# A gated feed-forward block on one core: one more weight tile folded on the vector engine, one router event instead of two, and a new order of the loads

## The chip, the cores and the metric

The kernel runs on one core of a Trainium2 chip. The metric is the device time of one execution in microseconds (us); the value before is the median of three runs. The engines are named as in the profile: PE is TensorE (PEld its weight loads), DVE is VectorE, ACT is ScalarE, POOL is GpSimd, SP is SyncE, which here only issues DMAs and waits.

## The reference

x is (2, 1024, 256). A quaternion layer turns the four channel quarters of x into each other by one 4x4 matrix per lane, built from `cond_256` and `q_right`, and scales by a gate. The FFT, the constant gate and the inverse FFT of the reference cancel to that scale. Expert 7 of a mixture then runs on all tokens, and its output is weighed by its softmax probability:

```python
x_rotated = hamilton(q_left_n, hamilton(x * gate, q_right_conj))
probs = softmax(x_rotated @ Wr.T)                 # 8 experts
h = gelu(x_rotated @ W1[7] + b1[7], approximate=False)   # 256 -> 1024
y = (h @ W2[7] + b2[7]) * probs[:, 7:8]                  # 1024 -> 256
out = x + y
```

## The kernel before, in words

**Rotation in the weights.** The rotation is linear, so it is folded into W1 and the router instead of being applied to x. The matrix R (P x P, L492) holds it for PE: `fold(i)` (L774) multiplies R with a piece of W1 in full fp32, into PSUM. The last two of the eight W1 tiles take another way: the four quaternion components of each W1 row are loaded into each quadrant of 32 partitions (L307 to L309), and DVE adds them, weighed by `column_M` (computed on POOL, L351 to L364), in `sum_last_w1` (L560 to L571).

**Precision.** Every operand is split in a high part of type fp32r and a low part (value minus high). A W1 piece is done when ACT has written `w1_hi` and DVE `w1_lo` (`w1_lo_ready` counts the pieces). A product is three fp32r matmuls: high by high, high by low, low by high.

**Blocks.** The 2048 tokens are four blocks of 512. x comes as squares (`x_sq`: 256-byte runs), which DVE turns by 32x32 transposes into `xT` (`turn_x`, L588). For each block and each of the eight F tiles (f), `first_product(b, f)` (L829) makes `pre` (six matmuls of 512 columns), ACT makes `h_hi` and `h_all` by two Gelu passes (`gelu`, L421), DVE makes `h_lo` (`low_hidden`, L595), and `turned_product(b, f)` (L848) adds W2 times h into two PSUM banks (six matmuls), two F tiles behind. The last block uses `second_product` with tokens as rows.

**Order on PE.** `first_fold`, `turn_first_x`, `fold(1)`, `opening` (which holds `fold(2)` in its middle), and then for each block f = 0 to 7. After f = 4 of blocks 0 and 2 stands `router(b // 2)` (L780): 32 matmul instructions with 32-column tiles that give the logits of two blocks.

**Order on DVE** in block 0 is written out by hand (L693 on): `split_w2(0)`, low_hidden 0, `split_w1(2)`, low_hidden 1, `split_w2(1)`, low_hidden 2, `turn_x(1)`, low_hidden 3, `sum_last_w1`, low_hidden 4, `last_w1_low`, `split_w2(2)`, `logits_of(0)`, low_hidden 5, `split_x`, `split_w2(3)`, low_hidden 6 and 7. `first_product(0, f)` waits for `w1_lo_ready` of f // 2, so f = 6 waits for `last_w1_low`.

**Probabilities.** After the router DVE transposes the logits and takes the maximum, POOL subtracts and raises e to the power (L368, L373), DVE sums, inverts and multiplies (`probability`), and SP spreads the result over the quadrants (`spread_prob`).

**Order on SP**, one queue: quats, x_first, half of block 0's squares, W1 tiles 4 and 5, W2 pieces 0 and 1, block 1's squares, the column quaternions, `w1_last` (four loads of 256 KB), W2 pieces 2 and 3, the other half of block 0's squares, b2, block 2's squares; then `spread_prob(0)`, a wait, and behind it block 3's squares and `x_last`.

Of the kernel before, what the change touches and what calls it, by code (L numbers as in the profile page):

```python
# [7 lines left out]
F32 = mybir.dt.float32  # L8
# [30 lines left out]
def adaln_ffn(nc, x, small, columns, W1_first, W1_rest, W2, b2, out):  # L39
# [3 lines left out]
    F = CHUNK * (1 + W1_rest.shape[0])  # L43
# [16 lines left out]
    N_CHUNKS = F // CHUNK  # L60
    W2_TILES = 2
    assert C == KC * P == CHUNK and KC == 2 and FT == 2 * N_CHUNKS and N_CHUNKS == 4
# [12 lines left out]
    with ExitStack() as ctx:  # L75
# [40 lines left out]
        w1_rest = sb("w1_rest", [P, N_CHUNKS - 2, KC, CHUNK])  # L116

        w1_last = sb("w1_last", [P, 4, KC, CHUNK])
# [13 lines left out]
        xT = [sb(f"xT{i}", [P, KC, BLOCK]) for i in range(2)]  # L132
# [6 lines left out]
        logits_wide = sb("logits_wide", [P, 2 * TT, SQ])  # L139
        logits = logits_wide[:, :, 0:NE]  # L140
        logit_max = sb("logit_max", [P, 2 * TT])
        shifted = sb("shifted", [P, 2 * TT, NE])
        e_const = sb("e_const", [P, 1])
        exps = [sb(f"exps{i}", [P, TT, NE]) for i in range(2)]
# [6 lines left out]
        y_sq = sb("y_sq", [P, SQUARES, LANES])  # L151
# [18 lines left out]
        logitsT = lT_bank[:, 0:2 * P].rearrange("p (j t) -> p j t", j=2 * TT)  # L170
# [4 lines left out]
        fold_banks = [None] + [bank[:, :].rearrange("p (k f) -> p k f", k=KC) for bank in (acc[3], lT_bank)]  # L175
# [5 lines left out]
        w1_loaded = [None] + [sem(f"w1_loaded{i}") for i in range(1, N_CHUNKS)]  # L181
# [4 lines left out]
        column_M_ready = sem("column_M_ready")  # L186
        w1_last_added = sem("w1_last_added")
# [61 lines left out]
        def chunk(i):  # L249
            return slice(i * CHUNK, (i + 1) * CHUNK)  # L250
# [21 lines left out]
        def _(sp):  # L272
# [24 lines left out]
            sp.dma_start(w1_rest[:, 1, :, :], W1_rest[1]).then_inc(w1_loaded[2], 16)  # L297
# [4 lines left out]

            load_w2(0)
# [12 lines left out]
            spread_prob(0)  # L316
            load_squares(3)
            sp.dma_start(x_last[:, :, :], x_blocks[LAST]).then_inc(last_x_loaded, 16)
            for b in range(LAST):
                if b > 0:  # L320
                    spread_prob(b)
# [14 lines left out]
        def _(pool):  # L336
# [29 lines left out]
            for pair in range(N_BLOCKS // 2):  # L366
                pool.wait_ge(max_ready, pair + 1)
                nc.gpsimd.tensor_tensor(shifted[:, :, :], logits,  # L368
                                        logit_max[:, :].unsqueeze(2).to_broadcast([P, 2 * TT, NE]),
                                        ALU.subtract).then_inc(shifted_ready, 1)  # L370
                pool.wait_ge(shifted_ready, pair + 1)
                for i in range(2):
                    nc.gpsimd.tensor_tensor(exps[i][:, :, :], e_const[:, :].unsqueeze(2).to_broadcast([P, TT, NE]),  # L373
                                            shifted[:, i * TT:(i + 1) * TT, :], ALU.pow).then_inc(exps_ready, 1)

        @block.scalar
        def _(act):
# [3 lines left out]
            act.dma_start(w1_rest[:, 0, :, :], W1_rest[0]).then_inc(w1_loaded[1], 16)  # L381
            nc.scalar.activation(gelu_scratch[:, :], warm[:, :], ACT.Gelu)

            def split_x(b, k):

                act.wait_ge(x_turned, turned(b - 1) + k + 1)
                nc.scalar.activation(xT_hi[b % 2][:, k, :], xT[b % 2][:, k, :], ACT.Copy,
# [27 lines left out]

            def last_w1_high():
                act.wait_ge(w1_last_added, 4 * KC)
                nc.scalar.activation(w1_hi[:, :, chunk(3)], w1_last_sum[:, :, :], ACT.Copy).then_inc(w1_hi_ready, 1)
# [36 lines left out]
            for b in range(N_BLOCKS):  # L455
                for f in range(FT):
# [5 lines left out]
                    if f == 4 and b < LAST:  # L462
                        for k in range(KC):
                            split_x(b + 1, k)
                        if b == 0:
                            last_w1_high()
# [4 lines left out]
        def _(dve):  # L471
# [50 lines left out]
            def split_x(b, k):  # L522
                dve.wait_ge(xT_hi_ready, KC * (b - 1) + k + 1)
                nc.vector.scalar_tensor_tensor(  # L524
                    out=xT_lo[b % 2][:, k, :], in0=xT[b % 2][:, k, :], scalar=scale[:, k:k + 1],
# [34 lines left out]
            def sum_last_w1():  # L560

                dve.wait_ge(column_M_ready, 1)
                dve.wait_ge(w1_loaded[3], 16 * QUADS)
                for k in range(KC):
                    nc.vector.tensor_scalar(w1_last_sum[:, k, :], w1_last[:, 0, k, :], column_M[:, k, 0:1], None,
                                            ALU.mult).then_inc(w1_last_added, 1)
                for o in range(1, 4):
                    for k in range(KC):
                        dve.wait_ge(w1_last_added, KC * (o - 1) + k + 1)
                        nc.vector.scalar_tensor_tensor(  # L570
                            out=w1_last_sum[:, k, :], in0=w1_last[:, o, k, :], scalar=column_M[:, k, o:o + 1],  # L571
                            in1=w1_last_sum[:, k, :], op0=ALU.mult, op1=ALU.add).then_inc(w1_last_added, 1)

            def last_w1_low():
                dve.wait_ge(w1_hi_ready, 3)
                nc.vector.tensor_tensor(w1_lo[:, :, chunk(3)], w1_last_sum[:, :, :], w1_hi[:, :, chunk(3)].bitcast(F32),
                                        ALU.subtract).then_inc(w1_lo_ready, 1)
# [9 lines left out]
            def turn_x(b):  # L587
                dve.wait_ge(x_sq_loaded[b], 16 * QUADS)  # L588
                for k in range(KC):

                    nc.vector.transpose(xT[b % 2][:, k, :].rearrange("p (j t s) -> p j s t", j=TT, s=QUADS),  # L591
# [10 lines left out]
            def logits_of(pair):  # L602
                dve.wait_ge(logitsT_done, pair + 1)
                nc.vector.transpose(logits_wide[:, :, :], logitsT).then_inc(logits_turned, 1)
                dve.wait_ge(logits_turned, pair + 1)
                nc.vector.tensor_reduce(logit_max[:, :], logits, AX.X, ALU.max).then_inc(max_ready, 1)  # L606

            def probability(b):
                dve.wait_ge(exps_ready, b + 1)
                nc.vector.tensor_reduce(exp_sum[:, :], exps[b % 2][:, :, :], AX.X, ALU.add).then_inc(sum_ready, 1)  # L610
# [3 lines left out]
                nc.vector.tensor_tensor(prob[b][:, :], exps[b % 2][:, :, NE - 1], inv_sum[:, :], ALU.mult).then_inc(prob_ready, 1)  # L614
                dve.wait_ge(prob_ready, b + 1)

            def turn_sums(b, k):
                dve.wait_ge(yT_ready, KC * b + k + 1)
                if b > 0:

                    dve.wait_ge(weighed_ready, b)
# [3 lines left out]
                for h in range(n_parts):  # L625
                    tokens = slice(h * BLOCK // n_parts, (h + 1) * BLOCK // n_parts)
                    rows = slice(h * SQUARES // n_parts, (h + 1) * SQUARES // n_parts)
                    last = nc.vector.transpose(y_sq[:, rows, k::KC].rearrange("p (s j) c -> p j s c", j=j),  # L628
# [3 lines left out]
            def weigh(b):  # L632
# [4 lines left out]
                nc.vector.tensor_tensor(weighed[:, :, :], y_sq[:, :, :],  # L637
# [55 lines left out]
            split_w2(0)  # L693
            for b in range(N_BLOCKS):
                low_hidden(b, 0)
                if b == 0:
                    split_w1(2)
# [3 lines left out]
                if b == 0:  # L701
                    split_w2(1)
# [290 lines left out]
```

## Time and profile before

| what | value |
|---|---|
| median of 3 runs | 103.41 us (103.25 to 103.62) |
| the profiled execution, its own time | 103.47 us |
| its span, first to last instruction | 101.4 us |
| PE busy | 97.7 us (96%), 516 matmul instructions |
| DVE busy | 67.2 us (66%) |
| ACT busy | 53.8 us (53%) |
| POOL busy | 28.0 us (28%) |
| DMA | 8.17 MB, 17808 of 20246 packets under 512 B |

The page divides the span in 40 slices of 2.54 us; a digit is a busy share in tenths. The chain of waits follows the work that ended last back to the start. Lines of a timeline give start and length in us, the engine, the line of the kernel, and in brackets how long the engine had been idle before and what released it.

### The profile page before, as it was taken

The page shows a single profiled execution, that of the slowest core. Times are in us where ns is not written, and L with a number is a line of the kernel's source. Part 1 is how long each engine was busy: PE and PEld are TensorE (multiplying, and loading weights), DVE is VectorE, ACT ScalarE, POOL GpSimd, SP SyncE. Part 2 cuts the span into 40 slices and gives each one's busy share as a digit, 9 for nine tenths or more (in the row PEclk, how much of TensorE's full clock was granted, in tenths as well). Part 3 has the DMA queues.
Part 4 walks back from the last instruction along what each step waited for, and adds up shares of the span by engine and source line. Part 5 has one row for each costly group of instructions (what it writes and reads, how often), then busy time and mean ns, then how long its engine had stood idle before and what let it go on. Part 6 is the DMA issues. An engine that isn't in the chain of part 4 may idle for free.

```text
span 101.4 us, 1451 instructions
## 1 busy us (share of the span) xinstructions
PE 97.7 (96%) x516; PEld 81.5 (80%) x516; DVE 67.2 (66%) x131; ACT 53.8 (53%) x89; POOL 28.0 (28%) x21
## 2 busy tenths in 40 slices
PE   6999999999999999999999999999999999999990
PEld 7679888778888888888888888788888888888980
DVE  1579689999940789486623695466922666599551
ACT  1467695854434955774408944854408944453600
POOL 3300054001999950000000000089998000000000
PEclk9999999999999999999999999999999999999999
DMA  2999999991000000129334100000054000007105
GB/s 65 311 246 250 209 221 214 222 187 25 0 0 0 0 6 1 5 54 211 150 84 99 26 1 0 6 0 0 0 119 90 1 0 0 6 5 176 26 20 187
DMA packets 20246, 8.17 MB, mean 81 GB/s; under 512 B 17808, under 2 KB 18704, under 8 KB 20240
## 3 DMA queue, kind: packets, MB, share of 16 engines
q1 hardware_dynamic: 19520, 7.30, 34.6%
q10 hardware_dynamic: 720, 0.79, 2.4%
q8 instruction: 4, 0.07, 0.3%
q14 instruction: 2, 0.02, 0.1%
HBM read 5.97 MB, written 2.10 MB: 80 GB/s over the span
## 4 chain that ended last, share of the span: by engine, by line
PE 93%; DMA 2%; DVE 2%; DVEq 0%; issue 0%
PE pre L842 41%; PE acc L865 21%; PE acc L869 11%; PE acc L879 4%; PE acc L887 4%; PE pre L806 3%; PE acc L761 2%; PE lT_bank L795 2%; DMA quats<-in_small 2%; PE acc L883 1%; PE acc L881 1%; DVE y L666 1%; PE acc L777 1%; PE lT_bank L777 1%; DVEq L75 0%; PE acc L771 0%
## 5 line engine op out<-in xcount | busy, mean ns | idle before, releaser
L430 ACT ACTIVATE h_hi<-pre,quats 128x512 fp32r<-128x512 f32 x32 | 22.1, 690 | 36.1 <-PE pre L842 33.9
L599 DVE TENSOR_TENSOR h_lo<-h_all,h_hi 128x512 fp32r<-128x512 f32 x32 | 22.0, 688 | 25.7 <-ACT h_all L432 25.7
L865 PE MATMUL acc<-h_hi,w_parts 128*128 128x512 f32 x96 | 25.7, 389 | 0.0
L842 PE MATMUL pre<-xT_hi,w_hi 128*128 128x512 f32 x60 | 23.6, 394 | 0.0
L842 PE MATMUL pre<-xT_lo,w_hi 128*128 128x512 f32 x60 | 23.4, 391 | 0.0
L373 POOL TENSOR_TENSOR exps<-e_const,shifted 128x32 f32<-128x32 f32 x4 | 22.3, 5580 | 0.2
L432 ACT ACTIVATE h_all<-pre,quats 128x512 f32<-128x512 f32 x32 | 21.9, 684 | 0.0
L865 PEld LDWEIGHTS acc<-h_hi,w_parts 128*128 128x128 f32 x96 | 18.0, 188 | 3.7
L842 PE MATMUL pre<-xT_hi,w_lo 128*128 128x512 f32 x60 | 18.5, 390 | 0.0
L869 PE MATMUL acc<-h_lo,w_parts 128*128 128x512 f32 x48 | 14.8, 389 | 0.0
L842 PEld LDWEIGHTS pre<-xT_hi,w_hi 128*128 128x128 f32 x60 | 11.3, 188 | 2.6 <-issue 0.4
L842 PEld LDWEIGHTS pre<-xT_hi,w_lo 128*128 128x128 f32 x60 | 11.3, 188 | 2.4
L842 PEld LDWEIGHTS pre<-xT_lo,w_hi 128*128 128x128 f32 x60 | 11.3, 188 | 2.1
L368 POOL TENSOR_TENSOR shifted<-logits_wide,logit_max 128x64 f32<-128x64 f32 x2 | 1.4, 702 | 38.0 <-DVE logit_max L606 38.0
L869 PEld LDWEIGHTS acc<-h_lo,w_parts 128*128 128x128 f32 x48 | 9.0, 188 | 1.9
L628 DVE STREAM_TRANSPOSE y_sq<-yT 128x256 f32<-128x256 f32 (+1 forms) x8 | 6.8, 868 | 0.3
L887 PE MATMUL acc<-w_parts,h_lo 128*128 128x256 f32 x32 | 6.1, 282 | 0.0
L591 DVE STREAM_TRANSPOSE xT<-x_sq 128x512 f32<-128x512 f32 x6 | 6.0, 1082 | 0.0
L887 PEld LDWEIGHTS acc<-w_parts,h_lo 128*128 128x128 f32 x32 | 5.1, 190 | 0.4
L879 PE MATMUL acc<-w_parts,h_hi 128*128 128x512 f32 x20 | 5.4, 390 | 0.0
L524 DVE SCALAR_TENSOR_TENSOR xT_lo<-xT,scale,xT_hi 128x512 fp32r<-128x512 f32 x6 | 4.3, 757 | 0.0
L879 PEld LDWEIGHTS acc<-w_parts,h_hi 128*128 128x128 f32 x20 | 3.7, 188 | 0.7
(87 smaller groups left out, 87.6 us busy)
## 6 DMA issues: line engine op xcount, KB each, us to landing
x_sq<-in_x SPq DMA_DIRECT2D x12, 128.0 KB, 4.5
w<-in_W SPq DMA_DIRECT2D x4, 256.0 KB, 6.4
w_last<-in_W_rest SPq DMA_DIRECT2D x4, 256.0 KB, 5.6
out<-out_sq SPq DMA_DIRECT2D x8, 128.0 KB, 2.7
x_sq<-in_x SPq DMA_DIRECT2D x8, 64.0 KB, 5.3
x_last<-in_x SPq DMA_DIRECT2D x1, 512.0 KB, 3.9
out<-out_sq SPq DMA_DIRECT2D x8, 64.0 KB, 2.2
w_first<-in_W_first ACTq DMA_DIRECT2D x2, 132.0 KB, 2.8
```

What stands on the lines that cost most here:

```text
L373: nc.gpsimd.tensor_tensor(exps[i][:, :, :], e_const[:, :].unsqueeze(2).to_broadcast([P, TT, NE]), shifted[:, i * TT:(i + 1) * TT, :], ALU. ...
L430: nc.scalar.activation(h_hi[:, s, :], pre_bank(b, f)[:, :], ACT.Gelu, bias=b1_cols[:, f:f + 1]).then_inc(h_hi_ready, 1)
L432: nc.scalar.activation(h_all[:, s, :], pre_bank(b, f)[:, :], ACT.Gelu, bias=b1_cols[:, f:f + 1]).then_inc(h_ready, 1)
L524: nc.vector.scalar_tensor_tensor(out=xT_lo[b % 2][:, k, :], in0=xT[b % 2][:, k, :], scalar=scale[:, k:k + 1], in1=xT_hi[b % 2][:, k, :].bi ...
L591: nc.vector.transpose(xT[b % 2][:, k, :].rearrange("p (j t s) -> p j s t", j=TT, s=QUADS), x_sq[b][:, :, k::KC].rearrange("p (s j) c -> p ...
L599: nc.vector.tensor_tensor(h_lo[:, s, :], h_all[:, s, :], h_hi[:, s, :].bitcast(F32), ALU.subtract).then_inc(h_lo_ready, 1)
L628: last = nc.vector.transpose(y_sq[:, rows, k::KC].rearrange("p (s j) c -> p j s c", j=j), yT[:, k, tokens].rearrange("p (j t s) -> p j s t ...
L842: last = nc.tensor.matmul(bank[:, :], w[:, k, cols], part_of_x[:, k, :], start=(n == 0), stop=(n == len(steps) - 1))
L865: nc.tensor.matmul(sums(b, k), w2_parts[:, f, i, k * P:(k + 1) * P], h_hi[:, s, :], start=(f == 0 and i == 0), stop=False)
L869: last = nc.tensor.matmul(sums(b, k), w2_parts[:, f, 0, k * P:(k + 1) * P], h_lo[:, s, :], start=False, stop=(f == FT - 1))
L879: nc.tensor.matmul(acc[j][:, :], rows, w2_parts[:, f, :, :], start=(f == 0), stop=False)
L887: return nc.tensor.matmul(acc_high[j], h_lo[:, f % SLOTS, j * P:(j + 1) * P], w2_parts[:, f, 0, :], start=False, stop=(f in (SINGLE - 1, F ...
```

## The change

- W1's tiles 4 and 5 were one piece for PE. Tile 4 stays with PE (`fold(2)`, 128 columns instead of 256). Tile 5 becomes `w1_late`: component rows in each quadrant, added by DVE as the last two are.
- DVE's sums are cut in halves (components 0 and 1, then 2 and 3) and set between other work of block 0.
- One `router()` for all four blocks, after f = 5 of block 1. Transpose, maximum and subtraction are done once for four blocks. `turn_x(1)` moves behind `last_w1_low`; `turn_x(3)` moves from block 2 to block 1.
- SP: the column quaternions move ahead of W2, block 1's squares behind both component loads and W2 piece 2; block 3's squares and `x_last` no longer stand behind `spread_prob(0)`.
- Results of blocks 0 to 2 are weighed and stored later; `xT` and `exps` have a buffer for each block, `y_sq` two.

```diff
+    PIECES = [(0, 2), (2, 4), (4, 5), (5, 6), (6, 8)]
+    LATE_W1 = 3
+    LAST_W1 = 4
...
+            sp.dma_start(column_quats[:, :], columns).then_inc(columns_loaded, 16)
             load_w2(0)
+            load_components(w1_late, W1_late, w1_loaded[LATE_W1])
             load_w2(1)
+            load_components(w1_last, W1_last, w1_loaded[LAST_W1])
+            load_w2(2)
             load_squares(1)
-            sp.dma_start(column_quats[:, :], columns).then_inc(columns_loaded, 16)
-            by_component = W1_rest[N_CHUNKS - 2].rearrange("(o l) k f -> l o (k f)", o=4)
-            for q in range(QUADS):
-                sp.dma_start(w1_last[q * SQ:(q + 1) * SQ, :, :, :].rearrange("l o k f -> l o (k f)"),
-                             by_component).then_inc(w1_loaded[3], 16)
-            load_w2(2)
             load_w2(3)
             load_first_squares(0)
...
             load_squares(2)
-            spread_prob(0)
             load_squares(3)
             sp.dma_start(x_last[:, :, :], x_blocks[LAST]).then_inc(last_x_loaded, 16)
+            spread_prob(0)
...
+            def late_w1_high():                       # ACT, after gelu(0, 1)
+                act.wait_ge(w1_late_added, 4 * KC)
...
+            def add_components(piece, total, half, added):
+                for o in (0, 1) if half == 0 else (2, 3):
+                    for k in range(KC):
+                        if o == 0:
+                            nc.vector.tensor_scalar(total[:, k, :], piece[:, 0, k, :], column_M[:, k, 0:1], None,
+                                                    ALU.mult).then_inc(added, 1)
+                        else:
+                            dve.wait_ge(added, KC * (o - 1) + k + 1)
+                            nc.vector.scalar_tensor_tensor(
+                                out=total[:, k, :], in0=piece[:, o, k, :], scalar=column_M[:, k, o:o + 1],
+                                in1=total[:, k, :], op0=ALU.mult, op1=ALU.add).then_inc(added, 1)
...
             split_w2(0)
+            sum_late_w1(0)
             for b in range(N_BLOCKS):
                 low_hidden(b, 0)
                 if b == 0:
+                    sum_late_w1(1)
                     split_w1(2)
...
                 low_hidden(b, 1)
                 if b == 0:
                     split_w2(1)
+                    late_w1_low()
...
                 low_hidden(b, 2)
+                if b == 0:
+                    sum_last_w1(0)
+                if b == 1:
+                    turn_x(2)
+                if b == 2:
+                    probability(1)
+                if b == LAST:
+                    weigh(2)
                 low_hidden(b, 3)
                 if b == 0:
-                    sum_last_w1()
+                    sum_last_w1(1)
+                    split_w2(2)
+                if b == 1:
+                    turn_x(LAST)
+                if b == 2:
+                    weigh(0)
...
                 low_hidden(b, 4)
                 if b == 0:
                     last_w1_low()
-                    split_w2(2)
-                if b % 2 == 0:
-                    logits_of(b // 2)
-                if b == 0:
+                    turn_x(1)
                     low_hidden(b, 5)
...
+                if b == 1:
+                    all_logits()
...
             def first_product(b, f):
-                if b == 0 and f % 2 == 0:
-                    pe.wait_ge(w1_lo_ready, f // 2)
+                if b == 0:
+                    pe.wait_ge(w1_lo_ready, max(i for i, (first, _) in enumerate(PIECES) if first <= f))
...
-                    if b % 2 == 0 and f == 4:
-                        router(b // 2)
+                    if b == 1 and f == 5:
+                        router()
```

## Rows read from the trace of the kernel before

**Rows 1.** The page: the chain that ended last, by engine.

```profile
PE 93%; DMA 2%; DVE 2%; DVEq 0%; issue 0%
```

**Rows 2.** The chain in order of time: start, length, engine, tile, line.

```profile
5.96 0.36 PE acc L771 x2
6.32 0.22 PE pre L771 x2
...
8.59 0.86 PE lT_bank L777 x4
...
19.55 1.01 PE lT_bank L795 x32
20.56 1.58 PE pre L842 x6
...
23.51 1.36 PE pre L842 x6
```

**Rows 3.** The timeline of all engines: PE and PEld in block 0.

```profile
13.27 0.41 PEld L869 LDWEIGHTS acc<-h_lo,w_parts 128*128 128x128 f32 x2
...
19.48 0.81 PEld L795 LDWEIGHTS lT_bank<-xT,wr_wide 128*32 128x32 f32 x32 [0.35 <-issue]
...
23.34 0.39 PE L842 MATMUL pre<-xT_hi,w_hi 128*128 128x512 f32 x1
```

**Rows 4.** The timeline of DVE in block 0.

```profile
10.59 0.69 DVE L584 TENSOR_TENSOR w_parts<-w,w_parts 128x512 fp32r<-128x512 f32 x1
12.22 0.69 DVE L599 TENSOR_TENSOR h_lo<-h_all,h_hi 128x512 fp32r<-128x512 f32 x1 [0.94 <-ACT h_all L432]
12.83 0.69 DVE L557 TENSOR_TENSOR w_lo<-lT_bank,w_hi 128x512 fp32r<-128x512 f32 x1
...
14.47 0.44 DVE L582 CAST w_parts<-w 128x512 fp32r<-128x512 f32 x1
14.94 0.69 DVE L584 TENSOR_TENSOR w_parts<-w,w_parts 128x512 fp32r<-128x512 f32 x1
...
18.76 0.62 DVE L565 TENSOR_SCALAR w_last_sum<-w_last,column_M 128x256 f32<-128x256 f32 x2
19.29 2.46 DVE L570 SCALAR_TENSOR_TENSOR w_last_sum<-w_last,column_M,w_last_sum 128x256 f32<-128x256 f32 x6
21.67 0.69 DVE L599 TENSOR_TENSOR h_lo<-h_all,h_hi 128x512 fp32r<-128x512 f32 x1
22.46 0.69 DVE L576 TENSOR_TENSOR w_lo<-w_last_sum,w_hi 128x512 fp32r<-128x512 f32 x1
```

**Rows 5.** The same timeline: other forms on DVE.

```profile
6.41 0.42 DVE L548 TENSOR_TENSOR w_lo<-acc,w_hi 128x256 fp32r<-128x256 f32 x1 [0.38 <-ACT w_hi L409]
6.78 1.10 DVE L541 STREAM_TRANSPOSE xT<-x_sq 128x256 f32<-128x256 f32 x2
...
25.34 1.45 DVE L524 SCALAR_TENSOR_TENSOR xT_lo<-xT,scale,xT_hi 128x512 fp32r<-128x512 f32 x2
```

**Rows 6.** The timeline of SP's queue: the issue of W2's first two pieces.

```profile
4.99 0.91 SPq L301 DMA_DIRECT2D w<-in_W  x2
```

**Rows 7.** The tile w_last: its four issues (ns, first and last start), and time to landing.

```profile
L309 SPq DMA_DIRECT2D w_last<-in_W_rest x4: 427/432/432, 9.7 to 11.1; - x4
...
DMA to landing us min/median/max: 4.5/5.6/7.5
```

**Rows 8.** Windows of 2 us: busy by engine, PEclk, DMA share, GB/s (the last column).

```profile
10.00:12.00 2.00, 2.00 (x16) 1.87 (x15) 1.25 (x4) 1.08 (x2) 0.00 (x0) 1.00 1.23 205
...
16.00:18.00 2.00, 2.00 (x10) 1.68 (x9) 2.00 (x3) 0.77 (x2) 0.31 (x1) 1.00 1.05 221
```

**Rows 9.** The timeline of POOL: the column matrix and the first powers.

```profile
13.66 0.25 POOL L351 TENSOR_TENSOR column_signed<-column_quats 128x32 f32<-128x32 f32 x1 [8.54 <-DMA column_quats<-in_columns]
...
15.78 0.53 POOL L364 TENSOR_TENSOR column_M<-column_pairs 128x8 f32<-128x8 f32 x1
...
25.66 11.14 POOL L373 TENSOR_TENSOR exps<-e_const,shifted 128x32 f32<-128x32 f32 x2
```

More of the change, by code:

```diff
@@ L36, in rotation_terms, with adaln_ffn @@
     return component, sign
-def adaln_ffn(nc, x, small, columns, W1_first, W1_rest, W2, b2, out):
+def adaln_ffn(nc, x, small, columns, W1_first, W1_second, W1_mid, W1_late, W1_last, W2, b2, out):
     n_batch, n_seq, C = x.shape
@@ L131, in adaln_ffn @@
         x_sq = [sb(f"x_sq{b}", [P, SQUARES, LANES]) for b in range(N_BLOCKS)]
-        xT = [sb(f"xT{i}", [P, KC, BLOCK]) for i in range(2)]
+        xT = [sb(f"xT{b}", [P, KC, BLOCK]) for b in range(N_BLOCKS)]
         xT_hi = [sb(f"xT_hi{i}", [P, KC, BLOCK], F32R) for i in range(2)]
@@ L150, in adaln_ffn @@
         yT = sb("yT", [P, KC, BLOCK])
-        y_sq = sb("y_sq", [P, SQUARES, LANES])
+        y_sq = [sb(f"y_sq{i}", [P, SQUARES, LANES]) for i in range(2)]
         weighed = sb("weighed", [P, SQUARES, LANES])
@@ L174, in adaln_ffn @@
         wr_ps = [bank[:, CHUNK:CHUNK + NE] for bank in acc[:KC]]
[L175 removed]
+        fold_banks = [None, acc[3][:, :].rearrange("p (k f) -> p k f", k=KC),
+                      lT_bank[:, 0:KC * P].rearrange("p (k f) -> p k f", k=KC)]
         q_loaded = sem("q_loaded")
@@ L180, in adaln_ffn @@
         w1_first_loaded = [sem(f"w1_first_loaded{k}") for k in range(KC)]
-        w1_loaded = [None] + [sem(f"w1_loaded{i}") for i in range(1, N_CHUNKS)]
+        w1_loaded = [None] + [sem(f"w1_loaded{i}") for i in range(1, len(PIECES))]
         columns_loaded = sem("columns_loaded")
@@ L365, in _ @@
                                     ALU.add).then_inc(column_M_ready, 1)
[L366 to L374, printed above, removed]
+            pool.wait_ge(max_ready, 1)
+            nc.gpsimd.tensor_tensor(shifted[:, :, :], logits,
+                                    logit_max[:, :].unsqueeze(2).to_broadcast([P, N_BLOCKS * TT, NE]),
+                                    ALU.subtract).then_inc(shifted_ready, 1)
+            pool.wait_ge(shifted_ready, 1)
+            for b in range(N_BLOCKS):
+                nc.gpsimd.tensor_tensor(exps[b][:, :, :], e_const[:, :].unsqueeze(2).to_broadcast([P, TT, NE]),
+                                        shifted[:, b * TT:(b + 1) * TT, :], ALU.pow).then_inc(exps_ready, 1)
         @block.scalar
@@ new lines, in sum_late_w1, with sum_last_w1, late_w1_low @@
+            def sum_late_w1(half):
+                if half == 0:
+                    dve.wait_ge(column_M_ready, 1)
+                    dve.wait_ge(w1_loaded[LATE_W1], 16 * QUADS)
+                add_components(w1_late, w1_late_sum, half, w1_late_added)
+            def sum_last_w1(half):
+                if half == 0:
+                    dve.wait_ge(w1_loaded[LAST_W1], 16 * QUADS)
+                add_components(w1_last, w1_last_sum, half, w1_last_added)
+            def late_w1_low():
+                dve.wait_ge(w1_hi_ready, LATE_W1)
+                nc.vector.tensor_tensor(w1_lo[:, :, chunk(LATE_W1)], w1_late_sum[:, :, :],
+                                        w1_hi[:, :, chunk(LATE_W1)].bitcast(F32), ALU.subtract).then_inc(w1_lo_ready, 1)
@@ L627, in turn_sums @@
                     rows = slice(h * SQUARES // n_parts, (h + 1) * SQUARES // n_parts)
-                    last = nc.vector.transpose(y_sq[:, rows, k::KC].rearrange("p (s j) c -> p j s c", j=j),
+                    last = nc.vector.transpose(y_sq[b % 2][:, rows, k::KC].rearrange("p (s j) c -> p j s c", j=j),
                                                yT[:, k, tokens].rearrange("p (j t s) -> p j s t", j=j, s=QUADS))
@@ L775, in fold, with router @@
                 pe.wait_ge(w1_loaded[i], 16)
+                piece = [None, w1_second, w1_mid][i]
                 for k in range(KC):
-                    nc.tensor.matmul(fold_banks[i][:, k, :], R[:, 4 * k:4 * k + 4, :], w1_rest[:, i - 1, k, :],
+                    nc.tensor.matmul(fold_banks[i][:, k, :], R[:, 4 * k:4 * k + 4, :], piece[:, k, :],
                                      start=True, stop=True).then_inc(folded, 1)
-            def router(pair):
-                if pair == 0:
-                    pe.wait_ge(wr_ready, KC)
-                    pe.wait_ge(xT_copied, KC)
-                    pe.wait_ge(w1_lo_ready, 2)
-                else:
-                    pe.wait_ge(logits_turned, pair)
-                pe.wait_ge(x_turned, turned(2 * pair + 1))
-                for i in range(2):
+            def router():
+                pe.wait_ge(wr_ready, KC)
+                pe.wait_ge(xT_copied, KC)
+                pe.wait_ge(w1_lo_ready, 2)
+                pe.wait_ge(x_turned, turned(LAST))
+                for i in range(N_BLOCKS):
                     tokens = xT[i][:, :, :].rearrange("p k (j s t) -> p k s j t", j=TT, s=QUADS)
```

122 lines of the change are left out of this document (61 added, 61 removed).

## The prediction, made before the changed kernel was run

> **What bounds the kernel now.** I read the chain of waits first: PE holds 93% of it [rows 1], and its pieces in order of time follow each other on PE without a gap from the first fold to the last product. So before the change no other engine is late, and only two things can move the time: work taken off PE, or a gap newly opened on it. Then I read the timelines of PE and DVE together around the pieces of W1, because there the reserve is thin: the low part of the last W1 piece ended at 22.46 + 0.69 = 23.15 us, and the first matmul that needs it started at 23.34 [rows 3, 4]. DVE reached that point late because its sums of the last piece began at 18.76 [rows 4], and the last of the four loads that they need, issued at 11.1, took up to 7.5 us, so it landed at about 18.6 [rows 7]. Chain, DVE and DMA meet at this place of block 0; the rest of the trace has DVE reserve.
>
> **What leaves PE.** (1) The fold in the middle of the opening takes 0.86 us for 256 columns [rows 2]; with 128 columns half of it, 0.43, goes. Two transposes of 128 columns took 0.22 in the chain, 0.11 each [rows 2], so four such instructions cost 0.44, the same. (2) A router event costs 1.01 us plus what it adds to the product behind it, 1.58 against the usual 1.36 [rows 2]: 1.23, twice 2.46. One event of 64 instructions costs one event and the stream of 32 more. That stream is between 0.81 (the span of the 32 weight loads [rows 3]) and 1.01 (all of the chain's piece), so the event is 2.04 to 2.24; I take 2.1, as the weight loads span only the stream itself. Saving 0.36. If PE stays the bound everywhere, the sum is -0.43 - 0.36 = -0.79 us.
>
> **When PE would arrive.** First product 6 of block 0 is the one that needs the last piece. Before, it began its first matmul at 23.34 [rows 3]. The fold's 0.43 and the first router's 1.23 stood ahead of it, so PE would now be there at 21.68. The router's 2.1 comes back later, in block 1, and block 2's 1.23 is gone.
>
> **When DVE can be done.** I go by starts, since instructions overlap a little: 0.61 for a 512-element subtraction (12.22 to 12.83), 0.47 for a cast (14.47 to 14.94), 0.53 for two scalings of 256, and (21.67 - 19.29) / 6 = 0.40 for one multiply-add of 256 [rows 4]; 0.37 for a subtraction of 256, and about 0.69 for a multiply-add of 512 (1.45 less the overlap, halved) [rows 5]. For 128 elements no row exists. A multiply-add of 128 lies between half of 0.40 and 0.40; by the step from 512 to 256 (0.29 for 256 elements) it is 0.40 - 0.145 = 0.25. A scaling of 128 lies between 0.13 and 0.265; I take 0.20.
>
> DVE is free at 10.59 + 0.61 = 11.20 [rows 4]. Then, in the new order: first half of the late sum 2 x 0.20 + 2 x 0.25 = 0.90; low_hidden 0, 0.61; second half 4 x 0.25 = 1.00; low part of tile 4, 0.37; low_hidden 1, 0.61; W2 piece 1, 0.47 + 0.61 = 1.08; late low part 0.37; low_hidden 2, 0.61. Together 5.55: DVE stands before the last sum at 16.75. Behind it: 0.53 + 2 x 0.40 = 1.33, low_hidden 3 0.61, second half 4 x 0.40 = 1.59, W2 piece 2 1.08, low_hidden 4 0.61, and the low part itself 0.69: 5.91. So the piece is done 5.91 after T, the start of the last sum. The matmul follows a release after between 0 and the 0.19 that it stood behind before; I take 0.1.
>
> With T at 16.75 the product starts at 22.76, already 1.1 us after PE is there. The new late tile (1.90 of sums and 0.37) fills DVE's idle time, 0.94 before low_hidden 0 [rows 4], and more. What used to stand behind `last_w1_low`, namely W2 piece 2 (1.08), now stands ahead of it, which outweighs much of the gain from moving `turn_x(1)` back.
>
> **T itself.** The last sum also needs its four loads, 1 MB in all. Counted in SP's and ACT's order, 3394 KB had to pass up to their end before; now 3266 KB, since tile 4 is 128 KB shorter, and the late tile's 512 KB stand where block 1's squares stood. The DMA engines are busy throughout (their share is at or over 1), at 221 GB/s in the stretch of these loads and 205 where the squares passed [rows 8]. So 128 KB give 0.6 us, and the exchange of 512 KB at 205 for 221 GB/s gives 0.2 to 0.3. The landing moves from 18.6 to 17.7. It can't be had earlier by issuing: SP issued them at 9.7 to 11.1 and they waited 4.5 to 7.5 us in the queues [rows 7]. So T is 17.7, and the bounds are 16.75 (the loads are no limit) and 18.6 (nothing gained).
>
> The Trainium skill ("DMA: Bandwidth & Descriptors", Specifications) puts the smallest transfer for line rate at 512 B; the squares are runs of 256 B, the late tile's 1 KB. The rows differ by only 8%; by the rule the exchange would give more and T would come nearer to its lower bound.
>
> The column matrix is no limit: its load takes the slot of 4.99 [rows 6]; even with the minimum of 4.5 to land it is there at 9.5, and POOL's steps take 15.78 + 0.53 - 13.66 = 2.65 [rows 9], so 12.15 at the latest and, with a queue that is shorter then, 11 to 11.5. The late tile itself, issued about 6 to 8, lands at 11 to 12. Each may hold low_hidden 0 by up to 0.9 us; its result is wanted at 13.27 - 0.43 = 12.84 [rows 3] and would be there at 11.20 + 0.90 + 0.69 = 12.79. A small PE gap can open here, but it costs nothing in the sum: DVE has 17.7 - 16.75 = 0.95 to spare before T, and PE has a larger gap ahead at product 6.
>
> **The sum.** Product 6 starts at 17.7 + 5.91 + 0.1 = 23.71 against 23.34: +0.37. Behind it stand 2.1 of router instead of 1.23: +0.87. Total +1.24. A gap of about 2.0 us (21.68 to 23.71) opens on PE.
>
> Behind product 6 I see nothing late. `turn_x(1)` follows at once and block 1's squares have landed by about 22. The two splits, W2 piece 3 and low_hidden 5 and 6 end 6.3 us after the low part starts, and PE wants low_hidden 6 about 7.0 after it. The powers: two took 11.14 [rows 9], four take 22.3 from about 50 us on, ready at 55.7, 61.2, 66.8 and 72.4; DVE asks for them at about 53.9, 62, 68 and 73. Only the first blocks it, 1.8 us, and the next low part is made at 57.2. The stores have several us. So the moved weighing and the second `y_sq` are costed at nothing; DVE's reserve of over 2 us in blocks 1 to 3 covers them.
>
> The profiled execution took 103.47 for a span of 101.4; what lies around the span I leave as it is. It is 0.06 above the median, so from the median: 103.41 + 1.24 = 104.65, given as 104.6.
>
> **The rivals.**
> A. PE stays the bound: 103.41 - 0.79 = 102.6. For it: PE's chain is unbroken now, and the saved 0.79 is real work. Against it: the low part would have to be done by 21.6, which needs T at 15.7, a microsecond before DVE can be there by the sum of durations, and two before the loads. It needs several of my intervals to be a tenth too long. 13%.
> B. The loads land before DVE needs them, T = 16.75: +1.24 - 0.95 = +0.29, so 103.7. For it: only one rate is behind my landing. 20%.
> C. The loads land no earlier than before, because the late tile's smaller runs or the longer queue eat the 128 KB: T = 18.6, +2.14, so 105.5. 12%.
> D. PE's clock falls in or behind the new gap. At 5.96 two transposes took 0.36, at 6.32 two like them 0.22 [rows 2]: PE starts at its lower level and reaches the upper one about there. If it fell to 1.2 GHz behind a gap of 2 us, up to the 6 us that passed at the lower level at the start could run at half speed again, costing up to 3.0 on top of the forecast: up to 107.6. Against it: the gap is one, and short. 5%.
>
> The Trainium skill ("TensorE: Matmul & The Clock Gate", Part 1) says that idle time brings PE back to its throttled state; no row of this trace shows such a fall.
>
> **How the numbers follow.** The forecast, T between 17.2 and 18.2, is 103.41 + 0.74 to + 1.74: 104.15 to 105.15, 50%. About 0.3% (0.3 us) is what a measurement of this kernel can tell from no change: 103.1 to 103.7. A gives faster, 0.13. B lies on the upper border of "same": some two thirds of it, 0.14. The rest is slower, 0.73. The range leaves out A and the far ends of C and D: 103.4 to 105.6.
>
> **What would show it.** Right: a PE gap of 1 to 2.5 us before first product 6 of block 0, released by DVE's `w_lo` of the last piece; the last sum starting at 17.2 to 18.2 behind a DMA wait; the router as one piece of 1.7 to 2.0 in block 1; the fold of tile 4 at about 0.43. Wrong: no gap there (A), a DVE without any wait up to the last sum (B), a start at 18.6 or later (C), or matmuls of 512 columns at twice their length behind the gap (D).

## The result and the profile after

The changed kernel is slower: 104.88 us in the median of 6 executions against 103.26 for the kernel before in the same runs, a ratio of 1.0139 with a 95% interval of 1.0072 to 1.0206, that is 0.7 to 2.1 us. (A ratio leaves out the executions that count as slow, here the one of 105.64, so it is not the quotient of the medians.) Forecast were 104.6 and +1.24. The executions of the changed kernel lie further apart than those of the other (104.07 to 105.64 against 102.75 to 103.62); the profiled one took 105.44, with a span of 103.5, so it stands above the middle. The spread turns out to be part of the answer (experiment 5).

The page of the profile after: busy time by engine, and the slices of PE and of the granted clock.

```profile
span 103.5 us, 1462 instructions
...
PE 97.2 (94%) x516; PEld 81.1 (78%) x516; DVE 68.9 (67%) x138; ACT 54.2 (52%) x90; POOL 25.4 (25%) x20
...
PE   7898999976999999999999999999999999999980
...
PEclk9999999999999999999999999999999999999999
```

PE has 0.5 us less to do than before and the span is 2.1 us longer. The digits 7 and 6 in slices 9 and 10 are the place: a gap on PE near 22 to 24 us. Before, the chain was PE's for 93% [rows 1]; now the page's line on the chain reads:

```profile
PE 73%; DMA 8%; SPq 8%; DVE 7%; issue 1%; DVEq 0%
```

The chain in order of time names what it runs through: the last load of W1's last piece, then only DVE, then PE.

```profile
9.74 8.55 DMA w_last<-in_W_last
18.32 0.62 DVE w_last_sum L583 x2
18.94 0.79 DVE w_last_sum L587 x2
19.73 0.60 DVE h_lo L632
20.34 1.58 DVE w_last_sum L587 x4
...
23.59 0.61 DVE w_lo L609
24.20 0.04 issue
24.24 1.65 PE pre L885 x6
...
46.29 1.89 PE lT_bank L837 x64
48.18 1.58 PE pre L885 x6
```

After 24.24 it is PE alone to its last product, as before. So the whole difference arises at first product 6 of block 0 and at the router. The timelines of DVE and PE (brackets: idle time before, and its releaser) answer to [rows 3] and [rows 4]:

```profile
11.94 0.48 DVE L583 TENSOR_SCALAR w_late_sum<-w_late,column_M 128x128 f32<-128x128 f32 x2 [0.30 <-DMA w_late<-in_W_late]
12.34 0.61 DVE L587 SCALAR_TENSOR_TENSOR w_late_sum<-w_late,column_M,w_late_sum 128x128 f32<-128x128 f32 x2
12.87 0.68 DVE L632 TENSOR_TENSOR h_lo<-h_all,h_hi 128x512 fp32r<-128x512 f32 x1
...
16.85 0.68 DVE L632 TENSOR_TENSOR h_lo<-h_all,h_hi 128x512 fp32r<-128x512 f32 x1
18.32 0.62 DVE L583 TENSOR_SCALAR w_last_sum<-w_last,column_M 128x256 f32<-128x256 f32 x2 [0.79 <-DMA w_last<-in_W_last]
...
23.50 0.68 DVE L609 TENSOR_TENSOR w_lo<-w_last_sum,w_hi 128x512 fp32r<-128x512 f32 x1
```

```profile
13.61 0.73 PE L912 MATMUL acc<-h_lo,w_parts 128*128 128x512 f32 x2 [0.23 <-DVE h_lo L632]
...
21.90 0.61 PE L912 MATMUL acc<-h_lo,w_parts 128*128 128x512 f32 x2
24.24 0.50 PE L885 MATMUL pre<-xT_hi,w_hi 128*128 128x512 f32 x1 [1.73 <-DVE w_lo L609]
```

DVE reaches the last sum behind low_hidden 2, waits 0.79 for the load, and has the low part ready at 24.18; PE starts product 6 at 24.24, having stood for 1.73. Before, the same matmul began at 23.34 [rows 3].

From the two spans the account is: product 6 starts 0.90 later. Its first matmul has no predecessor to overlap with, so the piece lasts 1.65 in the chain, of which 0.12 is not there in a flow of matmuls (24.24 + 1.65 = 25.89, against 23.51 + 1.36 = 24.87 before [rows 2]: 1.02 later). The router piece and its after-effect cost 1.89 + 1.58 - 1.36 = 2.11, where block 2's 1.23 stood: +0.88. Together 1.90; PE's last product ends at 99.85, before at 97.95.

### The profile page after: what moved, and what is told of

It is laid out like the page before. It is cut to its first block, busy times and chain, and to the rows that moved or that the text cites. A ratio compares the mean times of both kernels' runs of the same rounds, so it can differ in the third digit from the quotient of the medians.

```text
span 103.5 us, 1462 instructions
## 1 busy us (share of the span) xinstructions
PE 97.2 (94%) x516; PEld 81.1 (78%) x516; DVE 68.9 (67%) x138; ACT 54.2 (52%) x90; POOL 25.4 (25%) x20
## 4 chain that ended last, share of the span: by engine, by line
PE 73%; DMA 8%; SPq 8%; DVE 7%; issue 1%; DVEq 0%
PE pre L885 35%; PE acc L908 18%; PE acc L912 9%; DMA w_last<-in_W_last 8%; PE acc L922 4%; PE acc L930 3%; SPq L314 3%; SPq L286 2%; DVE w_last_sum L587 2%; PE lT_bank L837 2%; DVE h_lo L632 1%; PE acc L926 1%; PE acc L924 1%; DVE y L699 1%; SPq L309 1%
## 5 line engine op out<-in xcount | busy, mean ns | idle before, releaser
L398 ACT ACTIVATE xT_hi<-xT,scale 128x512 fp32r<-128x512 f32 x6 | 4.1, 721 | 1.7 <-DVE xT L624 1.7
L682 DVE TENSOR_TENSOR out_sq<-weighed,x_sq 128x1024 f32<-128x1024 f32 x3 | 3.7, 1223 | 1.8 <-DMA out<-out_sq 1.8
```

The source lines that it names most:

```text
L398: nc.scalar.activation(xT_hi[b % 2][:, k, :], xT[b][:, k, :], ACT.Copy, scale=scale[:, k:k + 1]).then_inc(xT_hi_ready, 1)
```

## The experiments

Two theories went to the chip. M: the last low part of W1 ends a chain on DVE that begins at T, the start of the last sum, and PE stands still for it; T is the later of DVE's own arrival and the landing of the last load. R: the time goes with the loads, by contention and late landings, and DVE's order costs nothing. Times of one job are compared with the kernel before in the same job (103.43 in the first, 103.47 in the second, 103.46 in the third).

**1. W2 piece 2 behind the last low part.**

```diff
                     sum_last_w1(1)
-                    split_w2(2)
...
                     last_w1_low()
+                    split_w2(2)
```

> The changed kernel with one edit: W2 piece 2 is split behind the last low part, not ahead of it. Theory M (the last low part of W1 ends a chain on DVE from the start of the last sum, and PE stands still for it): 1.08 us leave the chain, but ACT's high part (end of the sums plus about 0.7) is then the next to be waited for, so product 6 starts 0.9 to 1.1 us earlier; 103.9 to 104.0 for 104.9. The gap ahead of it falls from 2.2 to about 1.2. Theory R (the time goes with the loads: DMA contention and late landings, DVE's order costs nothing): no change, 104.9.

Measured: 103.83, ratio 1.0052 (1.0011 to 1.0092). The profiled execution had T at 16.84 and the low part at 21.13, 4.29 behind T; in the changed kernel it was 23.50 - 18.32 = 5.18. So 0.89 left the chain, and DVE next waited for ACT's high part (done at 21.10), as theory M has it. R, by which DVE's order costs nothing, is out in that form; what late loads add is read in experiment 5. But the waits of PE in this profile show what came in its place:

```profile
PEld acc L908 <- DVE w_parts L617: 0.6, 1, 0.6
PEld pre L885 <- DVE w_lo L609: 0.5, 1, 0.5
```

W2's piece 3 is split from 27.04 to 27.73, and PE, which could have gone on at 27.45, went on at 27.78: DVE's queue of block 0 is late as a whole, not at one point.

**2. The last piece without its loads.**

```diff
-            load_components(w1_last, W1_last, w1_loaded[LAST_W1])
...
-                add_components(w1_last, w1_last_sum, half, w1_last_added)
+                add_components(w1_late, w1_last_sum, half, w1_last_added, twice=True)
```

> The changed kernel without the four loads of W1's last piece (1 MB); the last sum reads the late piece's rows twice over instead, in the same eight instructions of 256 columns, so the outputs of tiles 6 and 7 are not the reference's. Theory M: the last sum starts when DVE is there, 17.1 to 17.5 in place of 18.3; product 6 is 0.8 to 1.2 us earlier and the time 103.7 to 104.1; the gap does not close, since DVE's own sum of durations still puts the low part behind PE's arrival at about 22. Theory R: the gap closes to nothing and the time falls by 2 us or more, to 102.9.

Measured: 104.24, ratio 1.0080 (1.0046 to 1.0114); T 16.78, product 6 at 22.69, PE's wait 0.8. The gap stays, where R had it close: with no load to wait for DVE is still 0.8 us behind PE, as M says. M's sizes missed somewhat: T is earlier than the 17.1 to 17.5 expected, and the time above the 103.7 to 104.1. The ten executions spread from 103.99 to 104.91, so part of the spread is there without the last load. The 1 MB of loads left out gives back only what T gives back: the end on PE is again T + 81.52 (experiment 5), so in this profile no contention stands beside it.

**3. Tile 5 back in PE's fold.** `PIECES = [(0, 2), (2, 4), (4, 6), (6, 8)]`, `w1_late` and all that belongs to it dropped.

> The changed kernel with tile 5 back in PE's fold (256 columns), all else kept: one router event, the new order of the loads and of DVE. Theory M: DVE loses 1.9 of sums and 0.37 ahead of the last sum, the loads 384 KB net, so the last sum starts near 16.4; PE has 0.43 more to fold. Product 6 starts near 22.5 instead of 24.2, and its wait is 0 to 0.3: 103.1 to 103.3, level with the kernel before, in which the fold's 0.43 is the same and the router's 0.35 is saved. If it is the moved loads or the one event that cost: 104.5 or more.

Measured: 103.37, ratio 0.9979 (0.9939 to 1.0019): level. T was 16.25, product 6 at 22.17, PE's weight load waited 0.3 for it. So the late tile is what makes the change slow; the one router event and the new order of SP and DVE together cost nothing that these times show. They don't gain the router's 0.36 either: from the start of the fold of this piece to PE's last product it is 89.36 here (8.42 to 97.78) and 89.52 before (8.43 to 97.95). The other 0.2 is lost where product 6 waits.

**4. The router as two events in block 1.**

```diff
-                    if b == 1 and f == 5:
-                        router()
+                    if b == 1 and f in (4, 5):
+                        router(f - 4)
```

> The changed kernel with its router as two events, behind f = 4 and f = 5 of block 1, half the matmuls in each; nothing else moves. By the working behind the prediction each event has about 0.4 us of its own beside its stream: +0.35, 105.2. Rival: the start of an event is hidden, only the stream counts: no change.

Measured: 105.12 in the median of four that range from 104.38 to 106.36, too wide for 0.35 us. The profile, of the slowest of the four, shows the event's own cost. Its chain shows the two events, 1.01 each with 1.58 behind them, the form of before, in place of 1.89 and 1.58:

```profile
44.21 1.01 PE lT_bank L837 x32
45.22 1.58 PE pre L886 x6
...
48.16 1.01 PE lT_bank L837 x32
49.17 1.58 PE pre L886 x6
```

Two events are 2.46, one is 2.11: 0.35. In this profile T was 18.96, and PE's last product ended at 100.85, which is T + 81.89; experiment 5 shows that without the second event it is T + 81.52.

**5. The changed kernel again.**

> The changed kernel once more, unchanged. The profiled executions so far had the last sum's start T at 18.32 (time 105.44), 18.96 with two router events (106.36). Theory M: the time is T + 87.1 in every execution, so whatever T this profile shows, 105.44 - 18.32 + T is its time within 0.15; and T differs from execution to execution with the landing of the last load. Theory R: the time and T are not tied.

Measured: the profiled execution took 104.03 with T at 16.93; expected from T alone 105.44 - 18.32 + 16.93 = 104.05. The rows of its DVE and PE timelines:

```profile
16.93 0.61 DVE L583 TENSOR_SCALAR w_last_sum<-w_last,column_M 128x256 f32<-128x256 f32 x2
...
22.84 0.50 PE L885 MATMUL pre<-xT_hi,w_hi 128*128 128x512 f32 x1 [0.70 <-DVE w_lo L609]
```

Here T has no wait for a DMA: the loads had landed (the slowest 7.2 us from its issue instead of 8.6), and DVE's own chain was the bound. From T to product 6 it is 5.91, in the other profile 5.92. PE's last products end here at 98.46, and T + 81.52 gives this end within 0.01 in four profiles: T 18.32 (99.85), 16.93 (98.46), 16.78 in experiment 2 (98.31), and 18.64 in experiment 6 (100.17).

The two T's are 1.39 apart, and only 0.79 of it is the wait for the last load. DVE itself stood before the last sum at 18.32 - 0.79 = 17.53 in the first profile: it was free for the late sum at 11.64 instead of 11.39, and then waited 0.30 for the late tile's load. In experiment 4 that wait was 1.07, and DVE stood there at 18.03. So both new loads push T, the late tile's by way of DVE's own arrival. With the later landings goes a lower rate of the DMA engines. The windows of 10 to 12 and of 16 to 18 us of the changed kernel's two executions (last column GB/s), first the one with the later landings:

```profile
10.00:12.00 2.00, 2.00 (x15) 1.82 (x14) 1.66 (x6) 1.36 (x3) 0.00 (x0) 1.00 1.02 200
...
16.00:18.00 2.00, 2.00 (x10) 1.68 (x9) 1.53 (x3) 1.37 (x3) 0.00 (x0) 1.00 1.14 184
```

```profile
10.00:12.00 2.00, 2.00 (x15) 1.83 (x14) 1.97 (x8) 1.20 (x3) 0.00 (x0) 1.00 1.04 265
...
16.00:18.00 2.00, 2.00 (x11) 1.65 (x10) 2.00 (x7) 0.81 (x2) 0.00 (x0) 1.00 1.23 234
```

Of the ten executions of the changed kernel with a known time, five lie between 104.03 and 104.35 and four between 105.4 and 105.64. The lower group, by the single profile in it, is what DVE alone makes of it; the upper one, by the single profile in it, is the late landings. Why the loads run at 200 and 184 in one execution and at 265 and 234 in another the runs don't show. The tenth execution took 107.0 and belongs to experiment 9.

**6. A load more ahead of the last piece.**

```diff
+            sp.dma_start(spare[:, :, :], W2[3]).then_inc(spare_loaded, 16)
             load_components(w1_last, W1_last, w1_loaded[LAST_W1])
```

> The changed kernel with one more load that nothing uses (256 KB of W2 into a spare tile), issued ahead of the four loads of W1's last piece. Theory M: 256 KB at 190 to 220 GB/s push T by 1.2 to 1.4 us, and the time by as much against the changed kernel of the same job: about 106.1 for 104.9. If DVE's own chain and not the landing set T in most executions, half of that or less.

Measured, by the two of its four executions at full clock (105.42 and 105.66): ratio 1.0195 (1.0150 to 1.0240) against 1.0101 (1.0041 to 1.0162) for the changed kernel in the same job, 1.0 us more by the middle values, less than the 1.2 to 1.4 expected, though the intervals allow them; in the profile T was 18.64 after a wait of 1.65 for the load. DVE was there at 16.99. A load pays into the time only beyond DVE's arrival, so an execution whose landing had reserve takes part of the 256 KB for nothing. The other two executions took 107.81 and 107.82, see experiment 9.

**7. Short sums.** Components 1 to 3 left out of both sums, and the loads of the last piece dropped.

```diff
-                for o in (0, 1) if half == 0 else (2, 3):
+                for o in (0,) if half == 0 else ():
```

> The changed kernel with its sums cut to the first component (the late and the last sum leave out components 1 to 3) and without the loads of the last piece; outputs of tiles 5 to 7 are not the reference's, and PE does all of its work. This takes 3.9 us from DVE and 1 MB from the loads, so PE should wait for nothing: its own saving shows alone, 0.43 of the fold and 0.36 of the router against the kernel before: 102.6. If something else of the change costs time on PE (contention, later blocks), 103.2 or more.

Measured: 102.73, ratio 0.9939 (0.9912 to 0.9966), that is 0.63 us under the kernel before, with 0.79 expected inside the interval. Neither the sums nor the loads of W1 hold PE any more. What the fold gives is less than its piece in the chain: 0.45 instead of 0.86 here,

```profile
7.66 1.01 PE pre L849 x8
8.67 0.45 PE lT_bank L823 x4
...
9.13 2.17 PE pre L849 x16
```

but the 16 matmuls behind it take 2.17 in the chain where they took 1.91. They need the high part of the second half of x, which ACT makes (`opening` waits for `first_xT_hi_ready`), and PE now comes to it first. Before, ACT was done at 8.84 and the first weight load behind the fold (PEld) came 0.23 later:

```profile
7.94 0.90 ACT L398 ACTIVATE xT_hi<-xT,scale 128x256 fp32r<-128x256 f32 x2
...
9.07 0.64 PEld L806 LDWEIGHTS pre<-xT_hi,w_hi 128*128 128x128 f32 x4
```

In the changed kernel (the profile of experiment 5) the load follows ACT's end by 0.05:

```profile
8.13 0.89 ACT L409 ACTIVATE xT_hi<-xT,scale 128x256 fp32r<-128x256 f32 x2
...
9.07 0.53 PEld L848 LDWEIGHTS pre<-xT_hi,w_hi 128*128 128x128 f32 x4
```

It is 0.04 to 0.05 in all nine profiles with the half fold, whenever the fold itself had begun (0.45 to 0.86 before that load). So ACT takes back a part of what the fold gives. Measured from the start of this fold to the start of first product 2, the kernel before and experiment 3 take 2.77 us; the kernels with the half fold take 2.46 (experiment 5), 2.47 (6), 2.48 (4), 2.49 (1), 2.55 (2), 2.65 (7) and 2.88 (the first profile of the changed kernel, whose squares of x landed late, so that ACT was late too and PE waited 0.26 for it behind the fold). So the fold is worth 0.3 in most of these profiles and nothing in one.

**8. Tile 5 on PE, and W2 piece 2 behind the last low part.** The edits of 3 and 1 together.

> Tile 5 back in PE's fold and W2 piece 2 split behind the last low part; one router event and the new order of the loads stay. A version that may beat the kernel before. Theory M: in the version without the second edit product 6 waited 0.3 us and PE ended 0.18 ahead of the kernel before; here the wait goes and the whole 0.36 of the router shows: 0.3 to 0.4 us under the kernel before. Rival: what moved behind product 6 makes product 7 or the product of W2 piece 3 late, as it did with the late tile (the wait went, W2 piece 3 came 0.3 late): level with the kernel before.

Measured: 103.19, ratio 0.9974 (0.9944 to 1.0004). In the profile the chain is PE's again and its last product ends at 97.43, against 97.95. Of these 0.52 us 0.16 is only that PE began this fold earlier (8.27 against 8.43); from there to the end it is 89.16 against 89.52, and the 0.36 is the router's.

**9. Two loads more ahead of the last piece** (512 KB that nothing uses).

> The changed kernel with two more loads that nothing uses (512 KB) ahead of the four loads of W1's last piece. Theory M without a change of clock: PE's last product ends at T + 81.52, as it did in four profiles with T from 16.78 to 18.64; T near 20.5, so 107.6, and matmuls of 512 columns behind the gap of 4 us at their usual distance of 0.23. Theory D (a gap long enough brings PE's clock down): matmuls at a distance near 0.43 behind the gap, for some microseconds, a granted clock under 1.00 in that stretch, and an end 1 to 3 us later than T + 81.52: 108.6 or more.

Measured: two executions, 108.19 (the profiled one) and 110.15. T was 19.55, a microsecond earlier than expected, so M alone has PE end at 101.07; it ended at 102.72, 1.65 later. The gap in the rows of PE, and what follows it:

```profile
25.46 0.50 PE L890 MATMUL pre<-xT_hi,w_hi 128*128 128x512 f32 x1 [3.11 <-DVE w_lo L614]
25.80 0.40 PE L890 MATMUL pre<-xT_lo,w_hi 128*128 128x512 f32 x1
...
27.27 1.91 PE L913 MATMUL acc<-h_hi,w_parts 128*128 128x512 f32 x4
28.98 1.05 PE L917 MATMUL acc<-h_lo,w_parts 128*128 128x512 f32 x2
...
31.30 1.09 PE L913 MATMUL acc<-h_hi,w_parts 128*128 128x512 f32 x4
```

and the windows of this kernel (the third value from the end is the granted clock):

```profile
24.00:26.00 2.00, 0.54 (x2) 0.48 (x3) 2.00 (x4) 0.96 (x2) 0.00 (x0) 1.00 0.66 114
26.00:28.00 2.00, 2.00 (x7) 1.59 (x6) 2.00 (x4) 1.31 (x2) 0.00 (x0) 0.64 1.08 231
28.00:30.00 2.00, 2.00 (x6) 1.52 (x6) 1.97 (x4) 1.29 (x3) 0.00 (x0) 0.50 0.90 164
30.00:32.00 2.00, 2.00 (x11) 1.60 (x10) 0.85 (x2) 0.50 (x1) 0.00 (x0) 1.00 0.60 137
```

Four matmuls of 512 columns take 1.91 at 27.27 and 1.09 at 31.30. PE came out of the gap at full clock and fell to 1.2 GHz about a microsecond later, while it was busy; it came back near 30. This is rival D, and theory M without it is too low by 1.65 here. The Trainium skill ("TensorE: Matmul & The Clock Gate", Part 1) has idle time bring PE back to its throttled state; this trace agrees, with 3.11 us of idle time ahead of the fall. The mean granted clock of this execution was 0.984, that of the other 0.963. The same 0.984 stands beside the 107.0 of experiment 5, and 0.984 and 0.979 beside the 107.8 of experiment 6, whose profiled execution had a gap of 2.47 and no fall. So one of ten executions of the changed kernel and two of four with one more load probably paid for the gap twice; their traces weren't taken, so this is argued from the clock alone.

**10. The late tile kept, and more taken off DVE.** Experiment 1's edit, and ACT makes the high parts of W2 pieces 2 and 3.

```diff
+            def w2_high(i):
+                tiles = slice(i * W2_TILES, (i + 1) * W2_TILES)
+                act.wait_ge(w2_loaded[i], 16)
+                nc.scalar.activation(w2_parts[:, tiles, 0, :], w2[:, tiles, :], ACT.Copy).then_inc(w2_act_ready, 1)
...
+                        w2_high(2)
                         last_w1_high()
```

> The changed kernel (late tile on DVE) with W2 piece 2 split behind the last low part, and ACT making the high parts of W2 pieces 2 and 3. DVE loses another 0.92 us of block 0 behind T. Theory M: in the version with the first edit alone PE waited 0.5 for the last low part, 0.2 for W2 piece 2 and then stood behind W2 piece 3; the second and third wait go, and the first stays since it hangs on T. About 0.3 us under that version: 103.5, level with the kernel before. If DVE's load behind T is not what is left, the time stays at 103.8.

Measured: 103.44, ratio 1.0010 (0.9974 to 1.0045), as expected. PE waited 0.5 for the last low part (T 17.27) and no longer for W2.

**11. Experiment 8 again.**

> The version with tile 5 in PE's fold and W2 piece 2 behind the last low part once more, to narrow its interval: ratio 0.9974 so far; by its profile the router's 0.37 us (0.36%) is all that it saves, so 0.9964 and an interval that leaves 1 out.

Measured: 103.28, ratio 0.9987 (0.9963 to 1.0010). The interval doesn't leave 1 out. In this profile T was 16.84 after a DMA wait of 0.71, PE's weight loads waited 0.5 for a W2 part and 0.5 for ACT's high part of x, and PE's last product ended at 97.93. The matmuls behind the W2 part began at 27.76, 0.29 late, and the restart costs its 0.12, together more than the router's 0.36. So in this profile, with its late landing, the order loses the router's gain.

**12. The same, with ACT's casts.**

> The same with ACT making the high parts of W2 pieces 2 and 3. Theory M: PE waited for nothing in the version without this, so nothing is gained: 103.1, the same ratio within 0.2%.

Measured: 103.24, ratio 0.9969 (0.9949 to 0.9988), the same as 8 within its interval and, of the versions that compute the whole reference, the only one whose interval lies below 1: 0.1 to 0.5 us faster than the kernel before. It is one of four close relatives (3, 8, 11, 12: 0.9979, 0.9974, 0.9987, 0.9969), so this interval alone proves little; but its profile too has 89.16 from the fold to the last product (8.46 to 97.62), the router's 0.36 less than before. By the medians of two jobs it is 1.6 faster than the changed one.

## Why the prediction was right, and where its steps were off

**The place and the mechanism** were as written: a gap on PE before first product 6 of block 0, released by DVE's low part of the last piece, the last sum behind a DMA wait. The gap was 1.73 in one profile and 0.70 in the other, against "about 2.0".

**T.** Forecast 17.7, bounds 16.75 and 18.6. Measured 18.32 and 16.93. Neither lies in the window of 17.2 to 18.2 that was to show it right; as a middle 17.7 holds, but the working took the landing for one number. It is a spread of about 1.4 us from one execution to the next, cut off below by DVE's arrival. That arrival (forecast 16.75) was 16.93 and 16.99 where the late tile had landed in time, and 17.53 and 18.03 where it hadn't. So the forecast and rivals B and C are not alternatives: both B's and nearly C's state occur in the same kernel. The step from 18.6 to 17.7 also took its second term high: 128 KB at 221 GB/s are 0.59, 512 KB at 205 instead of 221 are 0.19, which gives 17.8. And the rates of 205 and 221 in [rows 8] were one execution's: with the late tile's loads the window of 10 to 12 us ran at 200 in one execution and at 265 in another, so whether the length of the runs made the 205 these runs don't show.

**The chain from T**: forecast 5.91 and 0.1 to the matmul, measured 5.86 and 0.06, and ACT's step never showed. The unseen forms came out at 0.20 for a scaling of 128 columns (11.94 to 12.34, two) and 0.265 for a multiply-add (12.34 to 12.87, two), forecast 0.20 and 0.25. The term of the W2 piece, 1.08 by its rows, gave back only 0.89 when moved (experiment 1), since ACT's high part is next behind it.

**The router**: forecast 2.1, measured 2.11; saving 0.35 against 0.36 (experiment 4).

**When PE arrives** was mis-sized. The step took the fold's 0.43 as earlier arrival. The piece itself did shrink by 0.41, but the arrival gains 0.3 in most profiles, since the matmuls behind the shorter fold now wait for ACT's high part of x, which the working left out (experiment 7). In the first profile PE also lost time at low_hidden 0 (the wait shown at 13.61), since the late tile's loads landed at 11.94; by the flow of its matmuls PE would have reached product 6 at 21.90 + 0.45 = 22.35 and not at 21.68. In the sum this doesn't count, as written, because DVE is later still. The missing part of the fold's 0.43 made rival A's price, -0.79, too large: the measured one is -0.63 (experiment 7), though its interval still holds -0.79.

**The restart** was left out: the piece behind a gap is 0.12 longer in the chain.

**Rival A** fell in the changed kernel and holds once DVE's sums are cut (experiment 7). **Rival D** was written off because the gap is short. That was right for the two profiles, both at a clock of 1.00, but not safe: a gap of 3.1 brings the clock down, at 1.65 us against the "up to 3.0" of the prediction, and one execution of ten of the changed kernel has the mean clock that goes with it. The prediction read a low clock at the start from the lengths of two transposes (0.36 and 0.22); the granted clock of these microseconds stands at 1.00 in the trace, so that reading is not confirmed.

**Behind product 6** nothing was late, as forecast. The four powers took 22.02 us from 49.84, DVE waited 0.8 for the first one. It also waited 1.8 for the first stores, to which the prediction gave several microseconds of reserve; both waits were covered. Not foreseen: SP's queue stood for 3.47 us at the issue of W2 piece 3 at 15.36; it delayed the loads behind it, which weren't wanted before 24.

**What moves the median.** The forecast's +1.24 is near the measured ratio's 1.4, and that is partly luck. In the first profile PE's end moved by 1.90: the forecast's 1.24, 0.62 for the later T, 0.12 for the restart, 0.01 for the router, less 0.09 for the shorter chain. In the profile of experiment 5 it moved by only 0.51, T being 0.77 earlier than forecast. None of the ten executions lies between 104.35 and 105.4, where the forecast of 104.6 and the median of 104.88 both stand: they fall between two groups, and the prediction saw one. Executions with a fallen clock it didn't count.

## What to carry to other kernels

A microsecond taken off the busiest engine is worth only as much as the others can follow: here 0.3 us of fold were bought with 2.3 us of vector work on a queue that was to deliver the next weights. Before moving work, add up the second engine's instructions in their new order up to the first result that the first engine waits for; the sum was right to 0.2 us. Look also for the next thing that the first engine waits for once it is faster; here ACT took back 0.1 of the 0.4 us that the fold gave. Where such a point hangs on a load, ask for its landing in more than one profile, and leave reserve, since a gap may cost the clock on top.

## What of the hardware was not expected

- The same program's last load of W1 landed 1.3 us apart or more in two executions (at 18.29, and at 16.93 or earlier; 200 and 265 GB/s in one window, 184 and 234 in another). Over variants of it the landings are 2.1 us apart or more (T 16.84 without a wait, and 18.96 behind one), with no change in what was asked of the DMA up to that point.
- PE's granted clock fell about a microsecond after PE had gone back to work behind a gap of 3.11, not within it.
- POOL's steps for the column matrix took 1.31 us from first start to last end (7.65 to 8.96) where they had taken 2.65 at 13.66 [rows 9]. The first step took the same as before, the last 0.20 for 0.53. The rows after:

```profile
7.65 0.26 POOL L363 TENSOR_TENSOR column_signed<-column_quats 128x32 f32<-128x32 f32 x1 [2.39 <-DMA column_quats<-in_columns]
...
8.76 0.20 POOL L376 TENSOR_TENSOR column_M<-column_pairs 128x8 f32<-128x8 f32 x1
```

What they ran beside differs (DVE's instructions, the loads); which of it counts was not tried.
